# A three-layer cross network: sums by adding DMAs, one fp32 tile fewer, a shorter ring and first loads in smaller pieces

### Which function is being tuned?

```python
def _cin(x, Ws, bs):
    F0 = x.shape[1]
    h = x
    outs = []
    n = len(Ws)
    for i, (W, b) in enumerate(zip(Ws, bs)):
        L = W.shape[-1]
        Fk = h.shape[1]
        Wr = W.reshape(F0, Fk, L)
        z = jnp.einsum('bfd,bgd->bfgd', x, h)
        cur = jax.nn.relu(jnp.einsum('bfgd,fgl->bld', z, Wr) + b[None, :, None])
        if i != n - 1:
            h = cur[:, :L // 2]
            direct = cur[:, L // 2:]
        else:
            direct = cur
        outs.append(direct)
    return jnp.concatenate(outs, axis=1).sum(-1)
```

### What was edited?

The diff, with its core parts:

- GpSimd's two additions per chunk are replaced by one DMA on GpSimd's queue that adds direct (now one tile of two halves) to sums, in SBUF. ScalarE waits for that DMA before it writes the direct halves again.
- Group 7 of layer 2 has both of its tiles split by GpSimd; before, one was native. Native tiles are ten instead of eleven.
- The ring of z and zl has 8 groups instead of 12, and zh takes two tiles for every group.
- VectorE makes the products of the groups at steps 1 and 2, 5 and 6, 18 and 19, and 21 and 22 in one instruction each, except in the first and last iterations.
- The first loads of W0 and of xr come in smaller pieces; the first fold waits for the first two tiles of W0 only, and the products of group 1 come ahead of the second fold.
- ScalarE rounds the first half of W1 ahead of the first relu of layer 0, and the second half behind it; in the first iteration the relu of layer 1 is put at an earlier step.
- TensorE's matmuls are written in two functions, heads and lows, in the same order as before.

```diff
@@ -35,7 +35,7 @@
 XLOAD = 2
 SPARE = F * (F + 1) // 2 - 6 * P
 TILES = {0: 7, 1: 20, 2: 20}
-RING = 12
+RING = 8
 HIGHS = 8
 
 LAG = {0: 5, 1: 7, 2: 7}
@@ -47,7 +47,7 @@
 PS = PP
 MIX = {0: [VV, PN, PP, V1],
        1: [VV, PN, PP, PN, VV, PN, PP, PN, PN, PS],
-       2: [PP, PN, VV, PN, PP, PN, VV, PN, PN, PS]}
+       2: [PP, PN, VV, PN, PP, PN, VV, PP, PN, PS]}
 
 
 HALF = F // 2
@@ -311,10 +315,13 @@
 
             load_x3(0)
             sp.dma_start(xr[:, 0:GROUP, :], xr_rows[0, :, 0:GROUP, :]).then_inc(xr_first, 16)
-            sp.dma_start(stage[:, 0:TILES[0], :], w0a).then_inc(w0_in, 16)
-            sp.dma_start(stage[:, TILES[0]:2 * TILES[0], :], w0b).then_inc(w0_in, 16)
+            sp.dma_start(stage[:, 0:GROUP, :], w0a[:, 0:GROUP, :]).then_inc(w0_first, 16)
+            sp.dma_start(stage[:, TILES[0]:TILES[0] + GROUP, :], w0b[:, 0:GROUP, :]).then_inc(w0_first, 16)
             sp.dma_start(xr[:, GROUP:wide, :], xr_rows[0, :, GROUP:wide, :]).then_inc(xr_in[0], 16)
-            load_shifted(0, 1)
+            sp.dma_start(stage[:, GROUP:TILES[0], :], w0a[:, GROUP:TILES[0], :]).then_inc(w0_in, 16)
+            sp.dma_start(stage[:, TILES[0] + GROUP:2 * TILES[0], :], w0b[:, GROUP:TILES[0], :]).then_inc(w0_in, 16)
+            sp.dma_start(xr[:, wide:wide + GROUP, :], xr_rows[0, :, wide:wide + GROUP, :]).then_inc(xr_third, 16)
+            sp.dma_start(xr[:, wide + GROUP:TILES[0], :], xr_rows[0, :, wide + GROUP:TILES[0], :]).then_inc(xr_in[1], 16)
             sp.dma_start(bias[:], b).then_inc(bias_in, 16)
             load_weights(1, w1, *W1_HALVES[0], w1_in[0])
             for q in range(2):
@@ -352,23 +359,31 @@
 
         @block.vector
         def _(dve):
-            def make(i, s, par):
+            def make(i, s, par, many=1):
 
                 layer, g, off = STEPS[s]
                 v, _, _ = mix(i, s)
                 rw, n, slot = P, tiles_of(layer, g), slot_of(i, s)
-                over = groups_over(i, s)
+                over = groups_over(i, s + many - 1)
+                if many > 1:
+                    assert slot + many <= RING and n == GROUP == tiles_of(layer, g + 1) and STEPS[s + 1] == (layer, g + 1, off)
+                    assert mix(i, s)[0] == mix(i, s + 1)[0] == 0
+                    n = many * GROUP
                 if layer == 0 and isinstance(i, int) and i < 0 and g == 0:
                     dve.wait_ge(xr_first, 16)
                     dve.wait_ge(x3_ready, 1)
+                elif layer == 0 and isinstance(i, int) and i < 0 and g == 2:
+                    dve.wait_ge(xr_third, 16)
                 elif layer == 0:
-                    dve.wait_ge(xr_in[g // XLOAD], 16 * (i + 2))
+                    for q in range(g // XLOAD, (g + many - 1) // XLOAD + 1):
+                        dve.wait_ge(xr_in[q], 16 * (i + 2))
                     if g == 0:
                         dve.wait_ge(x3_ready, i + 2)
                 else:
 
                     nth = (i + off) // 2 if isinstance(i, int) else (i + off - (par + off) % 2) // 2
-                    dve.wait_ge(x_in[(par + off) % 2][g // XLOAD], 16 * (nth + 1))
+                    for q in range(g // XLOAD, (g + many - 1) // XLOAD + 1):
+                        dve.wait_ge(x_in[(par + off) % 2][q], 16 * (nth + 1))
                     if g == 0:
                         dve.wait_ge(h_ready[layer], 2 * (i + 1))
                 if v:
@@ -378,11 +393,11 @@
                 else:
                     if not (isinstance(i, int) and over <= RING):
                         dve.wait_ge(group_used, over - RING)
-                    to = z[0:rw, slot, 0:n, :]
+                    to = z_rows[0:rw, GROUP * slot:GROUP * slot + n, :]
                 t0 = GROUP * g
                 xs = xr if layer == 0 else xb[(par + off) % 2]
                 dve.tensor_tensor(to, xs[0:rw, t0:t0 + n, :], h[layer][0:rw, :].unsqueeze(1).to_broadcast([rw, n, B]),
-                                  ALU.mult).then_inc(z_made, 1)
+                                  ALU.mult).then_inc(z_made, many)
 
             def split(i, s):
 
@@ -402,7 +417,11 @@
 
                 split_after = {}
                 for s in steps_of(i):
-                    make(i, s, par)
+                    both = not (isinstance(i, int) and (i < 1 or i == D - 1))
+                    if both and s in TOGETHER:
+                        make(i, s, par, 2)
+                    elif not (both and s - 1 in TOGETHER):
+                        make(i, s, par)
                     if mix(i, s)[0]:
                         split_after[s + (1 if s != C_LAST else 0 if isinstance(i, int) and i < 1 else 2)] = s
                     if s in split_after:
@@ -411,16 +430,20 @@
                     split(i, s)
 
 
-            dve.memset(sum01[:], 0.0).then_inc(cleared, 1)
-            dve.memset(sum2[:], 0.0).then_inc(cleared, 1)
+            dve.memset(sums[:], 0.0).then_inc(cleared, 1)
             folded, first = stage_at(0, 0), STEP[0, 0]
-            make(-1, first, 1)
-            dve.wait_ge(w0_in, 32)
-            for t0, t1 in ((0, GROUP), (GROUP, TILES[0])):
+            def fold(t0, t1):
                 dve.tensor_tensor(stage[:, folded + t0:folded + t1, :], stage[:, t0:t1, :],
                                   stage[:, TILES[0] + t0:TILES[0] + t1, :], ALU.add).then_inc(w0_folded, 1)
-            for s in range(first + 1, first + 4):
-                make(-1, s, 1)
+
+            make(-1, first, 1)
+            dve.wait_ge(w0_first, 32)
+            fold(0, GROUP)
+            make(-1, first + 1, 1)
+            dve.wait_ge(w0_in, 32)
+            fold(GROUP, TILES[0])
+            make(-1, first + 2, 1)
+            make(-1, first + 3, 1)
             iteration(0, 0)
             with dve.Fori(0, (D - 4) // 2) as pair:
                 iteration(2 * pair + 1, 1)
@@ -431,13 +454,12 @@
             iteration(D, 0)
 
             dve.wait_ge(group_used, groups_over(D - 1, A_LAST))
-            dve.wait_ge(added01, D)
+            dve.wait_ge(summed, 16 * (D - 1))
             dve.scalar_tensor_tensor(sum01[H:L, :], acc[1][H:L, :], less[H:L, 1:2], sum01[H:L, :],
                                      ALU.max, ALU.add).then_inc(added01, 1)
             dve.wait_ge(group_used, groups_over(D - 1, B_LAST))
-            dve.wait_ge(added2, D - 1)
             dve.scalar_tensor_tensor(sum2[:], acc[2][:], less[:, 2:3], sum2[:], ALU.max, ALU.add).then_inc(added2, 1)
-            dve.wait_ge(added2, D)
+            dve.wait_ge(added2, 2)
             dve.wait_ge(group_used, groups_over(D, B_LAST))
             for n in range(2):
                 cols = slice(B // 2 * n, B // 2 * (n + 1))
@@ -474,8 +496,8 @@
             def relu_out(layer, i, h_free, group, direct):
 
                 act.wait_ge(group_used, group)
-                if layer == 1:
-                    act.wait_ge(added01, i + 1)
+                if layer == 1 and not (isinstance(i, int) and i < 1):
+                    act.wait_ge(summed, 16 * i)
                 if h_free is not None:
                     act.wait_ge(z_made, h_free)
                 for half in range(2):
@@ -503,7 +525,7 @@
 
                 number = isinstance(i, int)
                 for s in steps_of(i):
-                    if s == (STEP[2, 0] if number and i in (0, D - 1) else A_LAST + LAG[1]):
+                    if s == (STEP[0, 2] if number and i == 0 else STEP[2, 0] if number and i == D - 1 else A_LAST + LAG[1]):
                         relu_out(1, i, None if number and i < 1 else groups_over(i, B_LAST),
                                  groups_over(i, A_LAST), direct01[H:L, :])
                     if s == B_LAST + LAG[2] and not (number and (i < 1 or i == D - 1)):
@@ -524,6 +546,12 @@
             for layer, t in NATIVE:
                 if layer == 0:
                     act.activation(wn[:, NATIVE[0, t], :], stage[:, stage_at(0, t), :], ACT.Copy).then_inc(w0_native, 1)
+            def round_first(k):
+                t0, t1 = W1_HALVES[k]
+                act.wait_ge(w1_in[k], 16)
+                round_weights(1, [g for g in ORDER if t0 <= GROUP * g < t1])
+
+            round_first(0)
             act.wait_ge(bias_in, 16)
             act.wait_ge(group_used, groups_over(-1, C_LAST))
             for half in range(2):
@@ -531,10 +559,8 @@
                                bias=bias[0:H, 0:1]).then_inc(h_ready[1], 1)
             act.wait_ge(cleared, 1)
             act.activation(sum01[0:H, :], acc[0][H:L, :], ACT.Relu, bias=bias[H:L, 0:1]).then_inc(acc_read[0], 1)
+            round_first(1)
             copy_x3(-1, groups_over(-1, C_LAST))
-            for k, (t0, t1) in enumerate(W1_HALVES):
-                act.wait_ge(w1_in[k], 16)
-                round_weights(1, [g for g in ORDER if t0 <= GROUP * g < t1])
             iteration(0)
             with act.Fori(0, (D - 4) // 2) as pair:
                 iteration(2 * pair + 1)
@@ -585,41 +611,39 @@
             def split_products(i, s):
 
                 _, p, _ = mix(i, s)
```

(121 more changed lines are left out.)

### Where does the old version spend its time?

The page is one execution under the profiler, slowest core; times in us unless marked ns, Lnnn a source line. Parts: engine busy times, 40 slices in busy tenths (PEclk is TensorE's granted clock), DMA queues, the critical chain, the costliest instruction groups (busy, mean ns, idle before and its releaser), DMA issues. The chain is left out here.

```text
span 560.3 us, 7782 instructions
## 1 busy us (share of the span) xinstructions
PE 554.9 (99%) x2013; PEld 377.5 (67%) x2013; DVE 534.8 (95%) x484; ACT 388.4 (69%) x517; POOL 514.9 (92%) x336
## 2 busy tenths in 40 slices
PE   8999999999999999999999999999999999999997
PEld 3455677777776777777767767676676766767664
DVE  4689999999999999999999999999999999999985
ACT  2355786967769686786967769586786957768552
POOL 2287999999999999999999999999999999999995
PEclk9999999999999999999999999999999999999999
DMA  8996992936739184581927639194582927530001
GB/s 315 425 412 239 425 418 78 369 120 254 271 102 369 53 340 184 191 333 59 366 99 275 249 122 361 47 354 163 212 312 75 368 82 287 220 134 17 2 1 37
DMA packets 21103, 122.41 MB, mean 218 GB/s; under 512 B 2400, under 2 KB 3552, under 8 KB 8928
## 3 DMA queue, kind: packets, MB, share of 16 engines
q1 hardware_dynamic: 21088, 122.24, 57.1%
HBM read 121.70 MB, written 0.52 MB: 218 GB/s over the span
## 5 line engine op out<-in xcount | busy, mean ns | idle before, releaser
L593 POOL TENSOR_TENSOR zl<-z,zh 128x512 fp32r<-128x512 f32 (+1 forms) x273 | 461.5, 1735 | 16.8 <-ACT zh L472 16.6
L384 DVE TENSOR_TENSOR z<-xb,h_in 128x1024 f32<-128x1024 f32 x259 | 304.8, 1214 | 9.2 <-ACT h_in L530 4.1
L472 ACT ACTIVATE zh<-z 128x512 fp32r<-128x512 f32 (+1 forms) x273 | 214.6, 796 | 105.1 <-DVE z L384 93.4
L696 PE MATMUL acc<-zl,wh 128*128 128x512 f32 x531 | 247.1, 521 | 0.1
L696 PE MATMUL acc<-zh,wh 128*128 128x512 f32 x546 | 212.9, 394 | 0.0
L696 PE MATMUL acc<-zh,wl 128*128 128x512 f32 x500 | 196.7, 393 | 0.0
L696 PE MATMUL acc<-z,wn 128*128 128x512 f32 x334 | 170.3, 591 | 0.0
L696 PEld LDWEIGHTS acc<-zh,wh 128*128 128x128 f32 x546 | 102.8, 188 | 57.6 <-issue 31.7
L696 PEld LDWEIGHTS acc<-zl,wh 128*128 128x128 f32 x531 | 99.3, 188 | 56.5 <-issue 33.4
L472 ACT ACTIVATE zh<-zv 128x1024 fp32r<-128x1024 f32 (+1 forms) x91 | 87.2, 958 | 38.8 <-DVE zv L384 37.7
L696 PEld LDWEIGHTS acc<-zh,wl 128*128 128x128 f32 x500 | 93.7, 187 | 22.7 <-issue 0.5
(11 more groups left out here) (36 smaller groups left out, 85.9 us busy)
## 6 DMA issues: line engine op xcount, KB each, us to landing
xb<-in_x_rows SPq DMA_DIRECT2D x80, 1024.0 KB, 5.0
xr<-in_xr_rows SPq DMA_DIRECT2D x15, 1024.0 KB, 5.3
xr<-in_xr_rows SPq DMA_DIRECT2D x16, 768.0 KB, 4.5
x<-in_x_rows SPq DMA_DIRECT2D x16, 256.0 KB, 3.5
xb<-in_w SPq DMA_DIRECT2D x2, 768.0 KB, 12.4
xr<-in_xr_rows SPq DMA_DIRECT2D x2, 512.0 KB, 5.2
xb<-in_w SPq DMA_DIRECT2D x2, 512.0 KB, 10.3
xb<-in_w0a SPq DMA_DIRECT2D x1, 448.0 KB, 5.0
```

What stands on the lines that cost most here:

```text
L384: dve.tensor_tensor(to, xs[0:rw, t0:t0 + n, :], h[layer][0:rw, :].unsqueeze(1).to_broadcast([rw, n, B]), ALU.mult).then_inc(z_made, 1)
L472: act.activation(zh[0:rw, zh_at(i, s):zh_at(i, s) + k, :], src, ACT.Copy).then_inc(zh_ready, 1)
L593: pool.tensor_tensor(zl[0:rw, slot, 0:p, :], z[0:rw, slot, 0:p, :], hi.bitcast(F32), ALU.subtract).then_inc(pool_split, 1)
L696: mm = pe.matmul(into[:], w, zz, start=first and m == 0, stop=last and m == len(parts) - 1)
```

### What were the times without the change?

| what | value |
|---|---|
| median of 3 runs | 561.9 us (560.82 to 562.2) |
| the profiled execution | 562.05 us, span 560.3 us |
| busy over the span: PE, DVE, POOL, ACT | 554.9, 534.8, 514.9, 388.4 us |
| busy in 200 to 300 us: PE, DVE, POOL, ACT | 100.00, 99.71, 98.02, 74.55 us |
| granted TensorE clock, 200 to 300 us | 1.00 |
| DMA share and rate, 200 to 300 us | 0.58, 220 GB/s |
| HBM read over the span | 121.70 MB |

### Did it help?

About level: a run takes 0.48% more time than it did.

The changed kernel takes 564.36 us in the median (564.13 to 564.92, 5 runs), against 561.9 us before; the ratio is 1.0048, with an interval of 1.0037 to 1.006. It is slower by half a per cent, where 558.4 us was forecast. The profiled execution has a span of 562.6 us against 560.3 us.

What follows compares the result with a forecast made beforehand. TensorE was taken to set the pace, with VectorE and GpSimd close behind; 561.9 less 2.6 (fp32 tile), 0.6 (start) and 0.3 (earlier relu) gave 558.4 us, range 556.6 to 560.8.

Steps and rivals of the forecast that it cites:

- The steady gain: Group 7 of layer 2: one fp32 tile becomes a split tile, 0.16 to 0.17 us in each of 16 chunks, about 2.6 us.
- VectorE had to be relieved: VectorE, 99.7% busy: four merged products save some 0.07 us each, 0.3 us a chunk, more than the 0.17 TensorE gains.
- break-even of 1.5 us: GpSimd, per chunk: 1.1 us more work, two additions of 1.31 us fewer; issuing one DMA breaks even up to about 1.5 us.
- The slow case that was named: Adding DMA's issue holds GpSimd over 3 us, or holds VectorE up; TensorE waits for low parts, about 567 us; slower: 0.10.
- The earlier relu: Relu of layer 1 in chunk 0, put earlier: may give 0.3 us.
- the sum: Whole kernel: 561.9 - 2.6 (fp32 tile) - 0.6 (start) - 0.3 (earlier relu) = 558.4 us.
- The start: Layer 0 at the start: smaller first loads give back up to 0.9 us, counted as 0.6 us.
- The shorter ring: Ring of 8 groups: should not bind, since products run only 4 to 5 groups ahead of TensorE.

### Why was the prediction wrong?

The main cause of the slower kernel: two waits cost TensorE about 5 us in the first two iterations. In iteration 0, ScalarE's relu of layer 1, moved forward by the change, stood in front of a rounding whose product was ready (2.1 us). In iteration 1, the relu of layer 1 of the next chunk waited for the landing of the first adding DMA (2.9 us of the 3.6 us by which that iteration is longer). The steady part gave back 2.6 us and the two ends together some 0.8 us in the profiled pair. With the first adding DMA issued at step 1 instead of step 7 and the relu of layer 1 of chunk 0 at its old step, all else as changed, the kernel took 559.44 us instead of 564.36, and the kernel before 561.77 in the same series.

**The steady gain was right, and a little small.** The forecast was 0.16 to 0.17 us a chunk from one fp32 tile turned into three fp32r matmuls, 2.6 us in all 16 chunks. TensorE's steady iteration went from 33.49 to 33.29 us, that is 0.20 us, and iterations 2 to 14 alone gave 2.58 us (from 435.56 to 432.98 us). With both waits taken out and the old mix of fp32 and split tiles put back, the steady iteration was 33.49 us again.

**That VectorE had to be relieved for this was right too.** It was argued from its 99.7% of busy time and an estimated 0.07 us for each merged instruction. With both waits taken out, the kernel took 564.09 us without merging and 559.44 us with it, and its steady iteration 33.49 instead of 33.29 us. A merged product starts 2.20 us before the next instruction, two single ones take 2.27 us. In the Trainium skill, "VectorE: DVE Perf Modes", the section on the TRN2 errata says that operations with a source in SBUF pay a fixed cost for each instruction, so that one large tile pays it once; this trace agrees in direction, with those 0.07 us a pair.

**GpSimd was sized about right.** The price of issuing a DMA was left open, with a break-even of 1.5 us. In the steady part the instructions on either side of the issue start 1.85 us apart, where the same two without it start 1.25 us apart, so that it costs 0.6 us by the starts. The records behind it are 0.3 us longer, so that it costs 0.9 us at most by the ends. GpSimd's busy share in the steady stretch went from 98.02% to 96.93%. The slow case that was named, GpSimd held for over 3 us in every chunk, did not occur; the time came out slower by another way.

**The earlier relu had the wrong sign.** The step read: an earlier relu of layer 1 in chunk 0 may give 0.3 us. It cost 2.1 us. It rested on no row that shows where ScalarE stands at that moment. ScalarE took its instructions in the order of the program, and the relu needs all of layer 1: put in front of the rounding of the third group of layer 0, it made ScalarE wait 2.54 us with that group's product ready, and the rounding, the low part on GpSimd (2.38 us) and TensorE all moved back. In the kernel before this part alone gave 563.91 against 561.77 us, and putting it back in the changed kernel 562.48 against 564.36 us.

**The landing of the first adding DMA was not in the sum.** The forecast priced the adding DMA as GpSimd's time alone, the issue, and put nothing in the sum for its landing. In the steady part that holds: the DMA lands after 4.5 us, and no wait for it shows. In iteration 1 it is issued at step 7, six steps later than in all others, and took 11.4 us; ScalarE's relu waited 3.8 us for it and VectorE 3.2 us for the relu. The diff names a later step for that iteration (SUM_LATE, whose value STEP[1, 7] stands in the changed kernel), and it shows ScalarE's wait for the DMA as well. Issued at step 1 it still took 11.0 us, but nobody waited, and the time fell from 564.36 to 561.86 us. The traces speak for the loads beside it as the reason why it is slow. Its first packet began 4.6 and 4.9 us after the issue in these two kernels, against 1.4 us in the steady part, and its packets ran for 6.4 and 5.8 us instead of 2.8, with about 200 packets of other loads beginning among them, against none or one. That it is the first DMA of its kind is not enough: in the kernel without merged products the first one, too, was issued at step 1, had 24 packets of other loads beside it and landed after 5.8 us, while the second one of the kernel with the early issue had 31 beside it and took 7.8 us. No run changes the loads alone. The Trainium skill, "DMA: Bandwidth & Descriptors", section "Anatomy of one DMA — SWDGE (gpsimd) path", gives a fit of 2.0 us plus the bytes divided by 436e3; for 524,288 bytes that is 3.2 us, an estimate. The trace has 4.5 us undisturbed and 11.4 us beside other loads, and the measurement decides.

**The start was not a gain either.** The step read: smaller first loads give back 0.6 us. TensorE reached iteration 0 at 18.16 us in the profile of the changed kernel and at 18.10 to 19.01 us in five others with the same start (18.5 us in the mean of the six), against 18.61 and 18.20 us in two with the old one. That is no gain beyond the scatter. The split of W0 brings the first fold early, where TensorE isn't free yet, and the second late: the first fold starts at 6.0 to 6.3 us, but the fold of the other five tiles, which group 1 needs, starts at 9.5 to 10.4 us, where both folds began at 7.7 to 8.2 us before. In the five other kernels TensorE stood idle for 0.6 to 0.95 us in front of group 1; in the changed kernel itself layer 0 began late (8.66 us against 7.9 to 8.5), and the wait was nearly hidden. What the start is worth in the median wasn't measured alone.

**What stays of iteration 1.** With the first adding DMA issued at step 1 and the relu at its old step, iteration 1 takes 34.56 us against 33.85 us before the change, although the steady iteration is 0.2 us shorter. Against a steady iteration of the same kernel, its trace shows two pauses of TensorE that the kernel before doesn't have.

- The first is 0.3 us at 69.6 us, in front of the low part of the group right behind the one with the new mix. With the old mix it isn't there, but the other pause is longer (0.76 us).
- The second is 0.6 us at 83.5 us, in front of a low part that GpSimd began only at 81.1 us, after 1.7 us of waiting for ScalarE. ScalarE's rounding of the group before had waited 1.2 us for a merged product, against 0.2 us for a single one in the kernel before, and a relu and the next rounding stood behind it. With single products this pause shrinks to 0.06 us, but others of 1.4 us in all come in its place, and iteration 1 takes 35.35 us.

The shorter ring does not show: VectorE, which would have to wait for a free place in it, stood idle for 0.1 us in the whole of that iteration. These are readings of the traces; no run takes either pause out by itself and leaves the rest as it is.

### What carries over to other kernels?

Where an engine takes its instructions in the order of the program, as ScalarE did here, and a change moves one of them forward, look up what stands behind it in the queue and is ready: an instruction that waits there costs everything behind it. A transfer that replaces an addition needs two prices, the issue and the landing, and the landing must be taken for its worst place, which here was the first iterations, where the loads filled the DMA engines (a share of 1.01 in 60 to 80 us). When a steady gain is 0.2 us an iteration, each one-time wait of 3 us eats 15 iterations of it; so count the first two iterations by themselves.

### What did the runs show of the hardware?

An adding DMA of 512 KB within SBUF, issued by GpSimd, lands after 4.5 us in the median of its 15 uses (11.4 us at most), and moved the start of GpSimd's next instruction back by 0.6 us (1.85 us between the neighbours' starts instead of 1.25); the profiled duration of the issue is 0.87 us.

GpSimd's mean durations can mislead. Its 128x1024 subtraction is 2620 ns in the mean after the change and 2413 ns before (100 to 500 us), and the 128x512 one 1490 ns and 1306 ns:

```profile
L622 POOL TENSOR_TENSOR zl<-z,zh 128x1024 fp32r<-128x1024 f32 x97 | 247.5, 2620 | 12.1 <-ACT zh L494 12.1
...
L622 POOL TENSOR_TENSOR zl<-z,zh 128x512 fp32r<-128x512 f32 x120 | 168.0, 1490 | 0.0
```

But back to back these instructions start 2.36 and 1.25 us after one another in both kernels, so that the work has not become slower; the records only overlap more. The longer records begin right behind the issue of the adding DMA (2.40 us ahead of it, 2.70 us behind it) and last until GpSimd has stood idle. The distance between starts is the price to reckon with.
